# Input projection of a selected LSTM in blocks of 64 steps, kept in on-chip memory

### What does this kernel compute?

```python
# x: 1250 rows of 512. First a graph layer (10 propagation rounds), then an LSTM over
# the 1250 rows as time steps, with S = 4 sets of weights, one chosen in every step.
x = x + graph(layernorm(x), ...)
xs = layernorm(x)                                   # T = 1250, I = H = 512
def step(carry, x_t):
    h, c = carry
    logits = concatenate([h, c, x_t]) @ W_sel.T + b_sel      # 4 logits
    onehot = one_hot(argmax(logits), 4)
    g_all = einsum('bi,sgi->bsg', x_t, W_ih) + einsum('bh,sgh->bsg', h, W_hh) + b_ih + b_hh
    g = einsum('bsg,bs->bg', g_all, onehot)                  # gates of the chosen set
    i, f, g, o = split(g, 4)
    c = sigmoid(f) * c + sigmoid(i) * tanh(g)
    h = sigmoid(o) * tanh(c)
    return (h, c), h
x = x + scan(step, ..., xs)
```

### What was edited?

Blocks have 64 steps instead of 250 (20 blocks, so a block has as many steps as there are units). The gate inputs stay on chip in `gxb`, two blocks of 64 steps; nothing of them goes to memory. Each of the first 1,216 steps computes one unit for the next block. Its weights go from a ring of four slots, one DMA per unit, through a copy by GpSimd into `wcur`, and the 64 columns of x lie in `xcur`, so that TensorE's instructions have fixed addresses and no branches on the unit. ScalarE evicts the unit in place of VectorE. `WARM` is gone. The logit inputs are taken from a tile instead of a row loaded from memory. VectorE makes `osig` before `owsel`, and TensorE waits for `c_ready` ahead of the first logit products and for `owsel_ready` only ahead of the second.

```diff
-    TB = 250
+    TB = 64
+    BLOCKS = -(-N // TB)
+    UNITS = S * 4 * 4
+    AHEAD = (BLOCKS - 1) * TB
-    WARM = 3
...
+        gxb = sb("gxb", [P, 2 * TB, UNITS], f32)
+        wring = sb("wring", [P, SUB, KC, P], f32)
+        wcur = sb("wcur", [P, KC, P], f32)
+        xcur = sb("xcur", [P, KC, TB], f32)
...  SyncE, in the recurrence
+            with sp.Fori(1, (BLOCKS - 1) * S) as q:
+                for g in range(G):
+                    for u in range(SUB):
+                        sp.wait_ge(wcur_set, sp.snap(q * (G * SUB) + ((g - 1) * SUB + u + 1)))
+                        load_unit(q, g, u)
...  GpSimd
+            def logits_of(t):
+                pool.tensor_tensor(lx_now[:, :], lx_t[:, bass.ds(t // P, 1), :].rearrange("p t s -> p (t s)"),
+                                   ident[:, bass.ds(t % P, 1)].broadcast_to([P, S]), ALU.mult).then_inc(lx_set, 1)
...
+            with pool.Fori(0, BLOCKS - 1) as b:
+                pool.wait_ge(unit_out, pool.snap(b * TB + 1))
+                pool.tensor_copy(xcur[:, :, :], xT[:, :, bass.ds(b * TB + TB, TB)])
+                with pool.Fori(0, TB // SUB) as i:
+                    for u in range(SUB):
...
+                        pool.wait_ge(unit_out, n)
+                        pool.sem_inc(pieces_seen, 1)
+                        pool.tensor_copy(wcur[:, :, :], wring[:, u, :, :]).then_inc(wcur_set, 1)
+                        next_logits(t, n)
+                        keep_state(t, n)
...  ScalarE
+            def gates_of(t):
+                n = act.snap(t + 1)
+                act.wait_ge(pick_ready, n)
+                act.sem_inc(pick_seen, 1)
+                r = act.value_load(pick[0:1, 0:1], min_val=1, max_val=S)
+                act.activation(gx_now[:, :], gxb[:, bass.ds(t % (2 * TB), 1), bass.ds(r * (G * SUB) - G * SUB, G * SUB)].rearrange("p t c -> p (t c)"),
+                               ACT.Copy).then_inc(gx_set, 1)
...  the three tanh as before
+            with act.Fori(0, BLOCKS - 1) as b:
+                with act.Fori(0, TB) as i:
+                    n = gates_of(act.snap(b * TB + i))
+                    act.wait_ge(unit_mm, n)
+                    act.activation(gxb[:, bass.ds(((b + 1) % 2) * TB, TB), bass.ds(i, 1)].rearrange("p t c -> p (t c)"), unit_ps, ACT.Identity,
+                                   scale=gscale[:, bass.ds(i, 1)], bias=ubias[:, bass.ds(i, 1)]).then_inc(unit_out, 1)
...  VectorE, the first block and the cell
+            with dve.Fori(0, SG) as q:
+                for u in range(SUB):
+                    unit = dve.snap(q * SUB + u)
+                    dve.wait_ge(proj_mm, dve.snap(q * SUB + (u + 1)))
+                    dve.tensor_scalar(gxb[:, 0:TB, bass.ds(unit, 1)].rearrange("p t c -> p (t c)"), ps[:, 4 + u, 0:TB],
+                                      gscale[:, bass.ds(unit, 1)], ubias[:, bass.ds(unit, 1)], ALU.mult, ALU.add).then_inc(proj_out, 1)
...
                 dve.wait_ge(otan_ready, m)
+                dve.tensor_scalar(osig[:, :], otan[:, :], 1.0, float(2 ** B), ALU.add, ALU.mult).then_inc(osig_ready, 1)
+                dve.wait_ge(hist_free, m)
                 dve.scalar_tensor_tensor(out=owsel[:, :, :], ...
-                dve.wait_ge(hist_free, m)
-                dve.tensor_scalar(osig[:, :], otan[:, :], 1.0, float(2 ** B), ALU.add, ALU.mult).then_inc(osig_ready, 1)
...  TensorE
+            with pe.Fori(0, SG) as q:
+                for u in range(SUB):
+                    pe.wait_ge(wring_in[u], pe.snap(q * 16 + 16))
+                    pe.sem_inc(pieces_seen, 1)
+                    pe.wait_ge(proj_out, pe.snap(q * SUB + (u + 1)))
+                    for k in range(KC):
+                        last = nc.tensor.matmul(ps[:, 4 + u, 0:TB], wring[:, u, k, :], xT[:, k, 0:TB], start=(k == 0), stop=(k == KC - 1))
+                    last.then_inc(proj_mm, 1)
+                    pe.wait_ge(proj_mm, pe.snap(q * SUB + (u + 1)))
+                    pe.sem_inc(wring_free, 1)
...
-                pe.wait_ge(owsel_ready, n)
+                pe.wait_ge(c_ready, n)
                 for k in range(SUB):
                     nc.tensor.matmul(logit_ps, acts[:, 3 * SUB + k:3 * SUB + k + 1], wselT[:, k, :], start=False, stop=False)
                 pe.wait_ge(tanc_ready, n)
+                pe.wait_ge(owsel_ready, n)
...
+            with pe.Fori(0, AHEAD) as t:
+                n = pe.snap(t + 1)
+                step(t, n)
+                pe.wait_ge(wcur_set, n)
                 for k in range(KC):
+                    last = nc.tensor.matmul(unit_ps, wcur[:, k, :], xcur[:, k, :], start=(k == 0), stop=(k == KC - 1))
                 last.then_inc(unit_mm, 1)
...
+            with pe.Fori(AHEAD, N) as t:
                 step(t, pe.snap(t + 1))
-                for _ in range(WARM):
-                    nc.tensor.matmul(ps[:, 2, :], WH[:, 0, 0, 0, 0:P], WH[:, 0, 0, 0, :], start=True, stop=True)
```

More of the change, by code:

```diff
@@ L143, in gnn_then_selected_lstm @@
         WH = sb("WH", [P, S * KC, 2, 4, D], f16)
[L144 to L147, removed]
+        gxb = sb("gxb", [P, 2 * TB, UNITS], f32)
+        wst = gxb[:, TB:2 * TB, :].rearrange("p t c -> p (t c)").rearrange("p (b j n) -> p b j n", b=WB, j=2)
+        wring = sb("wring", [P, SUB, KC, P], f32)
+        wcur = sb("wcur", [P, KC, P], f32)
+        xcur = sb("xcur", [P, KC, TB], f32)
+        ubias = sb("ubias", [P, UNITS], f32)
         gx_now = sb("gx_now", [P, G * SUB], f32)
@@ L231, in gnn_then_selected_lstm @@
         graph_free = sem("graph_free")
-        wih_in = [sem(f"wih_in{g}") for g in range(G)]
         proj_mm = sem("proj_mm")
         proj_out = sem("proj_out")
-        gx_stored = sem("gx_stored")
         whh_in = [sem(f"whh_in{b}") for b in range(WB)]
@@ L239, in gnn_then_selected_lstm @@
         whh_low = [sem(f"whh_low{b}") for b in range(WB)]
-        wih_next_in = sem("wih_next_in")
+        wring_in = [sem(f"wring_in{u}") for u in range(SUB)]
+        wring_free = sem("wring_free")
+        wcur_set = sem("wcur_set")
         unit_mm = sem("unit_mm")
@@ L243, in gnn_then_selected_lstm @@
         rows_in = sem("rows_in")
-        gblk_in = [sem(f"gblk_in{b}") for b in range(2)]
         hist_free = sem("hist_free")
@@ L253, in gnn_then_selected_lstm @@
         scatter_seen = sem("scatter_seen")
-        stage_seen = sem("stage_seen")
+        pieces_seen = sem("pieces_seen")
+        block_seen = sem("block_seen")
         pick_seen = sem("pick_seen")
@@ L308, in _ @@
             sp.wait_ge(graph_free, 1)
-            for g in range(G):
[L310 to L323, removed]
@@ L325, in _ @@
-            with sp.Fori(0, S - 1) as s:
-                for g in range(G):
[L328 to L357, removed]
@@ L359, in _ @@
-            for u in range(SUB):
[L360 to L371, removed]
@@ L373, in _, with load_unit @@
-            sp.wait_ge(unit_mm, CHUNKS * SUB)
-            sp.wait_ge(wih_next_in, 16 * (CHUNKS + 1) * SUB)
-            sp.wait_ge(gx_stored, 16 * (SG + 2 + CHUNKS))
+            w_units = w_ih.rearrange("p s g (k u n) -> p s g k u n", k=KC, u=SUB)
+            order = [0, 1, 3, 2]
+            def load_unit(q, g, u):
+                sp.dma_start(wring[:, u, :, :], w_units[:, bass.ds(q % S, 1), order[g], :, u, :].rearrange("p a k n -> p (a k) n")
+                             ).then_inc(wring_in[u], 16)
@@ new lines, in _ @@
+            with sp.Fori(0, S) as q:
+                for g in range(G):
+                    for u in range(SUB):
+                        sp.wait_ge(wring_free, sp.snap(q * (G * SUB) + (g * SUB + u + 1)))
+                        load_unit(q, g, u)
+            sp.wait_ge(lx_out, 16)
+            sp.dma_start(pick_row[0:1, :], pick_dram.rearrange("(a t) -> a t", a=1)).then_inc(rows_in, 16)
+            sp.wait_ge(wring_free, UNITS + SUB)
+            for g in range(G):
+                for u in range(SUB):
+                    if g > 0:
+                        sp.wait_ge(wcur_set, (g - 1) * SUB + u + 1)
+                    load_unit(sp.snap(0), g, u)
@@ L377, in _ @@
+            with sp.Fori(1, (BLOCKS - 1) * S) as q:
+                for g in range(G):
+                    for u in range(SUB):
+                        sp.wait_ge(wcur_set, sp.snap(q * (G * SUB) + ((g - 1) * SUB + u + 1)))
+                        load_unit(q, g, u)
+            sp.wait_ge(wcur_set, AHEAD)
+            for u in range(SUB):
+                sp.wait_ge(wring_in[u], 16 * BLOCKS * SG)
             for t in range(RT):
@@ L472, in _, with keep_state, next_logits @@
                     part.then_inc(whh_low[b], 1)
-            pool.wait_ge(rows_in, 32)
+            pool.wait_ge(rows_in, 16)
             pool.wait_ge(lx_ready, 2)
[L476 to L481, removed]
+            def logits_of(t):
+                pool.tensor_tensor(lx_now[:, :], lx_t[:, bass.ds(t // P, 1), :].rearrange("p t s -> p (t s)"),
```

(131 more changed lines are left out.)

16 lines of the change are left out of this document (3 added, 13 removed).

### What did one profiled run look like?

One profiled execution on the slowest core, in us unless ns is written; L12 is line 12 of the kernel. 1 busy time (PEld: TensorE's weight loads), 2 busy tenths in 40 slices (PEclk: granted clock), 3 DMA queues, 4 the chain that ended last, 5 costly groups with the idle time before them and its releaser, 6 DMA issues.

```text
span 7337.9 us, 323868 instructions
## 1 busy us (share of the span) xinstructions
PE 6115.3 (83%) x121976; PEld 3563.8 (49%) x121977; DVE 3795.0 (52%) x19395; ACT 1243.2 (17%) x5345; POOL 949.8 (13%) x2893
## 2 busy tenths in 40 slices
PE   3465999778888888888888888888888888888887
PEld 3432444656666666444444444444444444444444
DVE  5524111345555555555566555556556666555555
ACT  0011000411111111111122111112112112111111
POOL 5713111400000000000000000000000000000000
PEclk6577999899999999999999999999999999999999
DMA  3220000722222222100000000000000000000000
GB/s 88 0 72 0 0 0 0 248 73 69 71 71 77 71 67 73 35 4 9 9 5 8 9 9 4 9 9 4 9 9 5 8 9 9 4 9 9 4 9 25
DMA packets 295055, 221.14 MB, mean 30 GB/s; under 512 B 137260, under 2 KB 270764, under 8 KB 292721
## 3 DMA queue, kind: packets, MB, share of 16 engines
q1 hardware_dynamic: 164724, 161.63, 6.7%
q10 hardware_dynamic: 106110, 59.01, 3.1%
q0 software_dynamic: 24192, 0.10, 1.0%
HBM read 161.33 MB, written 59.36 MB: 30 GB/s over the span
## 4 chain that ended last, share of the span: by engine, by line
PE 38%; DVE 28%; issue 7%; DMA 7%; SPq 1%; DVEq 0%; POOL 0%; POOLq 0%
PE ps L1047 28%; DVE hsum L862 8%; PE ps L1111 7%; DMA wih_next<-in_w_ih 7%; DVE osum L870 3%; DVE hparts L894 2%; DVE owsel L884 2%; DVE gates L867 2%; DVE hfull L891 2%; DVE osum L873 2%; DVE acts L880 2%; PE ps L1025 1%; DVE osig L887 1%; DVE cprod L876 1%; DVE hparts L892 1%
## 5 line engine op out<-in xcount | busy, mean ns | idle before, releaser
L1047 PE MATMUL ps<-WH,hparts 128*2 128x384 f16 x49760 | 2305.4, 326 | 243.0 <-issue 168.7
L1047 PEld LDWEIGHTS ps<-WH,hparts 128*2 128x2 f16 x49760 | 1139.0, 83 | 1013.6 <-issue 289.9
L862 DVE TRANSPOSE_TENSOR_REDUCE hsum<-ps 128x12 f32<-128x384 f32 x1250 | 724.1, 579 | 1586.5 <-PE ps L1047 1582.8
L483 POOL COPY xT<-hfull 128x4 f32 x1250 | 237.0, 190 | 4767.3 <-DVE hfull L891 4767.3
L1137 PE MATMUL ps<-WH 128*128 128x512 f16 x2982 | 816.7, 383 | 23.7 <-issue 8.1
L1056 PE MATMUL ps<-WH,hparts 128*2 128x128 f16 x40000 | 773.1, 219 | 16.1
L600 ACT ACTIVATE gx_now<-gblk 128x16 f32 x1250 | 269.6, 216 | 2983.2 <-DVE pick L856 2934.2
L1056 PEld LDWEIGHTS ps<-WH,hparts 128*2 128x2 f16 x40000 | 594.3, 83 | 363.9 <-issue 321.9
L1002 PE MATMUL ps<-O,Adj 128*128 128x512 f16 x3000 | 650.5, 380 | 77.2 <-DVEq L770 77.2
L1111 PE MATMUL ps<-xT,wih_next 128*128 x2048 | 500.7, 387 | 215.4 <-DMA wih_next<-in_w_ih 158.1
L1037 PE MATMUL ps<-wselT,acts 128*1 128x4 f32 x10000 | 428.6, 166 | 161.1 <-DVE owsel L884 139.9
(11 more groups left out here) (144 smaller groups left out, 5442.8 us busy)
## 6 DMA issues: line engine op xcount, KB each, us to landing
wih_next<-in_w_ih SPq DMA_DIRECT2D x260, 256.0 KB, 2.8
gblk<-gate_inputs ACTq DMA_DIRECT2D x48, 800.0 KB, 5.2
gate_inputs<-gx_next SPq DMA_DIRECT2D x64, 500.0 KB, 2.6
wst<-in_w_hh ACTq DMA_DIRECT2D x32, 512.0 KB, 7.2
wih<-in_w_ih SPq DMA_DIRECT2D x16, 1024.0 KB, 8.6
adjacency<-Adj SPq DMA_DIRECT2D x2, 6400.5 KB, 24.7
Adj<-adjacency SPq DMA_DIRECT2D x2, 6400.0 KB, 26.9
gate_inputs<-gstage SPq DMA_DIRECT2D x16, 500.0 KB, 6.2
```

Source lines behind the costliest of these rows:

```text
L862: dve.tensor_reduce(hsum[:, :], gate_ps.rearrange("p (c q) -> p c q", q=32), AX.X, ALU.add, apply_transpose=True).then_inc(turned, 1)
L1047: last = nc.tensor.matmul(gate_ps[32 * j:32 * j + 2, :], hparts[:, k, :], WH[:, s * KC + k, part, j, 0:3 * P], start=(k == 0 and part == 0 ...
```

### How long did it take before?

| what | value |
|---|---|
| time, median of 3 (lowest to highest) | 7,340.16 us (7,331.96 to 7,343.17) |
| profiled execution: its time, its span | 7,339.65 us, 7,337.9 us |
| mean granted TensorE clock | 0.961 |
| TensorE busy / its weight loads | 6,115.3 us (83%) / 3,563.8 us |
| VectorE busy | 3,795.0 us (52%) |
| ScalarE / GpSimd busy | 1,243.2 us (17%) / 949.8 us (13%) |
| moved by DMA | 221.14 MB |

### What did the forecast say?

The prediction took VectorE's chain to set the pace in nearly all recurrence steps. With the recurrence 366 us shorter (5,461 against 5,827 us) and the start 30 us shorter, it gave 6,945 us, range 6,890 to 7,090.

### Did it help?

Run time went down by 5.8%.

The kernel after takes 6,914.81 us, median of 4 runs (6,914.52 to 6,917.44), the kernel before 7,338.38 us in 4 runs: ratio 0.9424, 95% interval 0.9408 to 0.944. The profiled execution took 6,914.68 us with a span of 6,912.9 us. The prediction was 6,945 us.

The account below looks back on a forecast made before the run.

Parts of the forecast that it names:

- Eight pieces of weights with 64 columns take 0.85 to 1.1 us: TensorE, one unit in a recurrence step: float32 weight pieces near full clock at 0.10 to 0.14 us each.
- The unit fits where the idle-time matmuls stood: Recurrence steps on TensorE: a unit of 0.85 to 1.1 us about fits in place of three idle-time matmuls.
- Nearly all steps cost 4.37 us: Recurrence: 1,216 steps at 4.37 us and 34 at 4.34 make 5,461 us against 5,827, 366 us less.
- Sigmoid first is worth little: VectorE in each recurrence step: making osig before owsel shifts two operations of equal length; little gain, no size given.
- The start takes 30 us less: First projection: fewer columns, same weights; store to memory, reload and serial first loads go; estimated 30 us less.
- The sum: Whole kernel: recurrence 366 us less and start 30 us less, predicted 6,945 us; chance of faster 0.91.
- The way to the other side: Recurrence: loads stay 0.19 us or copy/waits add 0.1; TensorE limits, 4.78 us steps, about 7,440 us; slower 0.06.

### Why was the forecast right, and which of its steps were not?

**The main cause: a step with a unit became short because the unit itself is short and TensorE's sequencer no longer pauses around it.** A unit is the x part of 128 gate rows for a later block of steps: four float32 products of 128 x 128 weights on TensorE, eight pieces in the trace. Before, 256 steps with a unit of 250 columns, reached over branches and with computed addresses, took 5.91 us on average, and 994 without took 4.34 us. After, every step but the last 34 carries a unit of 64 columns at fixed addresses and takes 4.33 us on average in the early stretch, 4.25 us in the later one. Both properties are needed. With 256 columns in the new kernel it took 7,829.98 us, and a step whose guess of the set was right 4.65 us instead of 3.77. In the kernel before, 64 columns with branches and computed addresses left in made the mean step with a unit 6.2 us; fixed addresses without branches and 250 columns made it 5.14 us; both together made it 4.59 us.

**The time by stage.** The first cell products of the recurrence start at 1,475.5 us before and 1,517.6 us after, 42 us later. From there to the end it took 5,862 us before and 5,395 us after, 467 us less. Of these, 94 us are the order of two VectorE operations (the output gate's sigmoid and the logit weights made from it) and of TensorE's waits for them, measured by putting the old order back, which made the kernel 7,013.94 us. The other 373 us are the steps that had carried a unit before. With the old order in the new kernel they take 4.44 us on average against 5.91 (with 29% and 30% repeated products, so alike): 256 x 1.47 = 376 us. The short unit and the fixed addresses, put into the kernel before, gave 1.32 of these 1.47 us. The 0.15 us left, 38 us in all, belong to the rest of the change (nothing stored to memory and loaded back, the unit evicted by ScalarE instead of VectorE), which was not tried apart. The 960 steps that carry a unit only now pay nothing for it: in the later stretch the mean step is 4.31 us with the old order, against 4.34 before. 467 - 42 = 425 us is the difference of the two spans.

**"Eight pieces of weights with 64 columns take 0.85 to 1.1 us": held.** It came from 80 pieces that took 0.196 us each at a clock of 0.56; its 0.10 to 0.14 us a piece are 0.80 to 1.12 us for eight. Measured: 1.10 us, the upper end. The Trainium skill, page "TensorE: Matmul & The Clock Gate", section "LDWEIGHTS (loading the stationary operand)", puts a load at the number of its columns over 1.2, in ns, which is 107 ns for 128 columns. By that rule eight loads are 0.85 us as an estimate; the trace shows 0.97 us of loads in a unit at full clock, a little above it, and 1.78 us at the half clock of the first block.

**"The unit fits where the idle-time matmuls stood": held.** Those took 0.82 us. In a step of 3.77 us the logits follow the unit with no gap, so it fits with nothing to spare: the chain of what ended last now runs through it (15% of the span), and with 256 columns the 0.89 us more in it added 0.88 us to that step.

**"Nearly all steps cost 4.37 us": held, but one term had no reason.** Without the gain of the new order the recurrence took (7,013 - 1,524 - 28) / 1,250 = 4.37 us a step, where 28 us is about the tail behind the last step. But TensorE stood idle for 0.96 us (0.83 us on average) ahead of each unit before, and the forecast put this gap at nothing without naming it. The change took it away; as far as the forecast goes that was luck: with branches and computed addresses left in, 64 columns kept a gap of 0.76 us on average and gained nothing. The profile had put most of the gap down to the transfer of the weights. With transfers and waits left as they were, and only branches and computed addresses gone, it shrank to 0.11 us on average. The Trainium skill, page "Advanced Engine Details and Errata", section "Control Flow Timing", gives about 108 ns for a compare-and-branch; two of them on the way to a unit would be an estimated 0.2 us, a part of it. Branches and addresses were not tried apart.

**"Sigmoid first is worth little": this step failed.** The reason given was that two operations of equal length change places. That reads durations and not waits. The product that follows needs the sigmoid and ScalarE's tanh. It started 0.11 us after the sigmoid's end in both orders. In the old one the tanh had ended at the same moment as the sigmoid; in the new one the sigmoid ends earlier, and the product starts 0.04 us after the tanh, 0.08 us earlier in the step. With the old order of the two operations and of TensorE's waits put back, the kernel took 99 us more, 94 of them in the recurrence.

**"The start takes 30 us less": this step failed, with the sign wrong.** The first cell products came 42 us later than before. TensorE's work on the first block began at the same time (1,348 us before, 1,349 us after). Before, 64 units of 250 columns took 110 us, 1.71 us each at a clock of 0.99; after, 64 units of 64 columns took 162 us: 1.96 us each at a clock of 0.50, and a stop for its own result, 2.40 us or more in all. The tail behind them did shrink, from 17 us to 7 us. Without the stop the kernel took 6,872.63 us, 42 us less, and the first block was still at 0.50, even in 55 us in which TensorE had no pause. The forecast took fewer columns for less time and did not ask what the clock would be.

**The sum.** From the first cell products to the end the time was forecast to fall by 366 us and fell by 467: 101 us more, nearly all of it the 94 us of the order. (The forecast let the recurrence begin at 1,482 us, where the first unit starts, and not at the first cell products, 1,475.5 us; these differences don't depend on it.) The start was forecast to fall by 30 us and rose by 42: 72 us worse. The two errors cancel but for 29 us, and that is luck: the 6,914.81 us lie closer to the forecast of 6,945 us than its parts deserve.

**The way to the other side** was that the loads keep the 0.19 us which they show with 250 columns. It did not come: in the kernel after the mean duration is still 191 ns a load, but loads overlap each other and eight of them take 0.97 us. A mean duration of overlapping instructions is not their pace.

### What carries over to other kernels?

Work moved into a gap must fit with its sequencer time included: give it fixed addresses and no branches, and size it to the gap by the pace of its instructions, not by their mean duration. On the critical path, look at what each small operation waits for last: here an independent operation stood ahead of the one that was waited for, and changing their places took 0.08 us out of every step. When work is cut into smaller pieces ahead of the main loop, ask what clock TensorE will be granted with them.

### What did the runs show of the hardware that wasn't expected?

- Making TensorE's work shorter made the stretch slower. In the kernel before, with the unit cut from 1.95 to 1.10 us and pauses of 0.85 and 0.57 us around it, TensorE was busy 76% of the stretch and the granted clock fell from 1.00 to 0.85; with the same short unit and hardly any pause (fixed addresses, no branches) it was busy 90% and the clock was 1.00.
- In the first block of the new kernel without TensorE's stop for its own result, TensorE was busy 55.00 of the 55 us from 1,408 to 1,463 us with products of 64 columns, and still had a clock of 0.50. In the kernel before, the products of 250 columns were busy 91 of 91 us from 1,349 to 1,440 us, behind the same pause of 20 us, and had 0.99. So a busy TensorE without pauses can stay at half clock, and the stops were not what kept it there. What did isn't settled by these runs: in the recurrence steps with units of 64 columns ran at 1.00.
- The product of the output gate's sigmoid and the tanh started 0.10 or 0.11 us after the sigmoid's end in every step looked at, in either order, though the sigmoid is made on VectorE itself. Other results of VectorE were used by VectorE 0.03 to 0.04 us after their end (the sum of the cell products, the first product of the cell state). Why this one takes longer isn't settled; it is the only one of them that waits for a second result which comes at about the same time.
- GpSimd's copy of 128 x 512 float32 (0.61 us) ran beside VectorE's small operations on the logits in the steps with a unit, and their mean durations did not change (the one that marks the largest logit 209 ns, the one that makes the number of the set 145 or 146 ns, before and after).
